# Moving the placing of the rows to mend from ahead of the second list's sort to behind the first step's scans

## What was changed

A new function `place_fix` holds lines 1774 to 1790 as they were. They are taken away from ahead of `sort_runs(1)`, and the function is called once, behind the scans of step 0, half 1. No instruction is added or dropped.

```diff
+            def place_fix():
+
+                dve.memset(fixs[:, :], 0.0)
+                dve.wait_ge(end_found, 16)
+                dve.tensor_scalar(e_(3), endf[:, :], 1.0, None, ALU.subtract)
+                dve.tensor_tensor(e_(4), e_(0), e_(2), ALU.is_equal)
...
+                dve.tensor_scalar(edge_i[:, 7:8], e_(7), SKIP, None, ALU.add).then_inc(fix_placed, 1)
+                flush()
...
-            dve.memset(fixs[:, :], 0.0)
-            dve.wait_ge(end_found, 16)
-            dve.tensor_scalar(e_(3), endf[:, :], 1.0, None, ALU.subtract)
-            dve.tensor_tensor(e_(4), e_(0), e_(2), ALU.is_equal)
...
-            dve.tensor_scalar(edge_i[:, 7:8], e_(7), SKIP, None, ALU.add).then_inc(fix_placed, 1)
-            flush()
...
                     edge_scans(k, u)
+                    if (k, u) == (0, 1):
+                        place_fix()
             with dve.Fori(STATIC_STEPS, steps) as k:
```

More of the change, by code:

```diff
@@ L1671, in heads @@
                 return v.rearrange("p t (h e) -> p t h e", e=EXPERTS)
+            def place_fix():
[3 more added lines that the diff above has]
+                dve.tensor_tensor(e_(4), e_(0), e_(2), ALU.is_equal)
+                dve.tensor_scalar(e_(5), e_(0), float(M), None, ALU.is_lt)
+                dve.tensor_scalar(e_(6), partf[:, :], 1.0, c_(4), ALU.add, ALU.mult)
+                dve.tensor_scalar(e_(7), partf[:, :], c_(5), None, ALU.mult)
+                flush()
+                dve.tensor_tensor(e_(4), e_(4), e_(5), ALU.mult)
+                dve.tensor_tensor(e_(6), e_(3), e_(6), ALU.is_lt)
+                dve.scalar_tensor_tensor(out=e_(7), in0=e_(3), scalar=-SKIP, in1=e_(7), op0=ALU.add, op1=ALU.add)
+                flush()
+                dve.tensor_tensor(e_(4), e_(4), e_(6), ALU.mult)
+                flush()
+                dve.tensor_tensor(e_(7), e_(7), e_(4), ALU.mult)
+                flush()
+                dve.tensor_scalar(edge_i[:, 7:8], e_(7), SKIP, None, ALU.add).then_inc(fix_placed, 1)
+                flush()
             def own_terms():
@@ L1771, in _ @@
             flush()
-            dve.memset(fixs[:, :], 0.0)
-            dve.wait_ge(end_found, 16)
-            dve.tensor_scalar(e_(3), endf[:, :], 1.0, None, ALU.subtract)
-            dve.tensor_tensor(e_(4), e_(0), e_(2), ALU.is_equal)
-            dve.tensor_scalar(e_(5), e_(0), float(M), None, ALU.is_lt)
-            dve.tensor_scalar(e_(6), partf[:, :], 1.0, c_(4), ALU.add, ALU.mult)
-            dve.tensor_scalar(e_(7), partf[:, :], c_(5), None, ALU.mult)
-            flush()
[L1782 to L1789, removed]
-            dve.tensor_scalar(edge_i[:, 7:8], e_(7), SKIP, None, ALU.add).then_inc(fix_placed, 1)
-            flush()
             steps = dve.value_load(cnti[0:1, 0:1], min_val=MIN_STEPS, max_val=COLS // (2 * T))
```

## The computation

```
h = (x_flat @ W_gat);  a_src, a_dst = sums of h * att per head
e     = leaky_relu(a_src[src] + a_dst[dst], 0.2)          # per edge and head
alpha = softmax of e over the edges with the same dst
agg   = segment_sum(h[src] * alpha, dst) + b_gat
scores = mean over heads of layernorm(agg);  top 2 of 4 experts, softmax weights
out   = sum over experts of weight * (gelu(x W1 + b1) W2 + b2)
```

## The kernel as it stood

| what | value |
|---|---|
| median of 3 runs | 3124.36 us (3124.16 to 3129.34) |
| profiled execution, its own time | 3121.95 us |
| its span | 3120.2 us |
| DVE busy | 1894.8 us, 61% |
| POOL busy | 1338.0 us, 43% |
| PE busy | 1012.3 us, 32% |
| chain that ended last, by engine | POOL 34%, DVE 21%, issue 14%, PE 12% |

### One profiled run, no edit

How to read it: one execution, slowest core, us unless ns; L and a number is a source line. 1 busy time by engine, 2 the same in 40 slices (tenths; PEclk the granted TensorE clock), 3 DMA queues, 4 the chain that set the end, 5 groups by cost and what they waited for, 6 DMA issues and landing times.

```text
span 3120.2 us, 21657 instructions
## 1 busy us (share of the span) xinstructions
PE 1012.3 (32%) x4867; PEld 680.5 (22%) x4867; DVE 1894.8 (61%) x3889; ACT 688.0 (22%) x1494; POOL 1338.0 (43%) x1344
## 2 busy tenths in 40 slices
PE   6777774999765007900741000000000000000000
PEld 3455442666544004600430000000000000000000
DVE  5999999997899771099995566111611111003788
ACT  3555552444333003300320000000000000000344
POOL 0000000000000027777047777777776777773750
PEclk9767775999877558955775555555555555555555
DMA  2222329822100101211111112112141221112567
GB/s 56 69 70 74 78 71 363 223 78 74 48 34 21 29 21 56 76 18 9 35 48 32 22 19 23 22 19 23 27 42 18 30 31 8 22 18 82 167 200 229
DMA packets 233361, 201.33 MB, mean 65 GB/s; under 512 B 76687, under 2 KB 181421, under 8 KB 232766
## 3 DMA queue, kind: packets, MB, share of 16 engines
q1 hardware_dynamic: 160112, 113.12, 13.3%
q0 software_dynamic: 49856, 44.80, 8.4%
q10 hardware_dynamic: 23314, 42.60, 3.9%
HBM read 93.52 MB, written 106.87 MB: 64 GB/s over the span
## 4 chain that ended last, share of the span: by engine, by line
POOL 34%; DVE 21%; issue 14%; PE 12%; DVEq 12%; DMA 4%; ACT 2%; SPq 0%; ACTq 0%; POOLq 0%
POOL sb_rows_g L695 29%; DVE sb_xi L1554 5%; DVE sb_xi L1561 4%; DVEq L1570 4%; POOL scr_adst_at_starts L699 4%; PE bank L924 4%; PE bank L914 3%; DVE sb_inv L1258 2%; DVEq L1289 2%; PE bank L840 2%; DVEq L1279 2%; DMA out_x<-sb_y_new 1%; PE bank L903 1%; DVE sb_stats L1231 1%; DVEq L1600 1%
## 5 line engine op out<-in xcount | busy, mean ns | idle before, releaser
L695 POOL DMA_INDIRECT sb_rows_g<-scr_node,sb_srcs x1024 | 1029.9, 1006 | 414.9 <-issue 311.7
L1561 DVE TENSOR_TENSOR sb_xi<-sb_xi 128x512 f32<-128x512 f32 (+2 forms) x852 | 429.1, 570 | 35.8 <-ACT sb_xi L1073 20.3
L1809 DVE TENSOR_TENSOR sb_score<-sb_rows_g,sb_df 128x256 f32<-128x256 f32 x16 | 7.0, 434 | 676.7 <-DMA sb_rows_g<-scr_node,sb_srcs 676.4
L903 PE MATMUL bank<-sb_ident,sb_xi 128*128 128x128 f32 x448 | 100.1, 412 | 532.9 <-DVE sb_xi L1555 327.9
L914 PE MATMUL bank<-sb_tnT_in,sb_w 128*128 128x512 f32 x512 | 246.2, 635 | 63.8 <-DVE sb_sinks L1657 37.7
L695 POOL DMA_INDIRECT sb_hid_y<-scr_level,sb_row_at x8 | 8.0, 995 | 597.9 <-DVE sb_row_at L1317 595.7
L924 PE MATMUL bank<-sb_w,sb_hid_y 128*128 128x128 f32 x2048 | 262.6, 282 | 0.0
L1554 DVE TENSOR_TENSOR sb_xi<-sb_xi 128x1024 f32<-128x1024 f32 (+2 forms) x258 | 243.5, 944 | 25.4 <-ACT sb_xi L1078 8.8
L1555 DVE TENSOR_TENSOR sb_xi<-sb_xi 128x1024 f32<-128x1024 f32 (+2 forms) x258 | 244.8, 949 | 0.0
L924 PEld LDWEIGHTS bank<-sb_w,sb_hid_y 128*128 128x128 f32 x2048 | 238.2, 192 | 29.0 <-issue 29.0
L1111 ACT ACTIVATE sb_ex<-sb_ex 128x512 f32<-128x512 f32 x16 | 10.1, 629 | 968.9 <-DVE sb_ex L1822 968.9
(11 more groups left out here) (334 smaller groups left out, 1660.1 us busy)
## 6 DMA issues: line engine op xcount, KB each, us to landing
scr_expert_out<-sb_y_new ACTq DMA_DIRECT2D x64, 512.0 KB, 3.7
sb_y_in<-scr_expert_out SPq DMA_DIRECT2D x32, 1024.0 KB, 6.7
scr_state<-sb_zeros POOLq DMA_DIRECT2D x6, 4096.0 KB, 55.8
sb_rows_g<-scr_node,sb_srcs POOLq DMA_INDIRECT x1024, 2.4
scr_state<-sb_state SPq DMA_DIRECT2D x16, 768.0 KB, 3.5
scr_tnT<-sb_tnT SPq DMA_DIRECT2D x34, 256.0 KB, 2.0
sb_tnT_in<-scr_tnT ACTq DMA_DIRECT2D x34, 256.0 KB, 2.7
sb_xa<-in_x SPq DMA_DIRECT2D x64, 128.0 KB, 2.6
```

The lines of the kernel that those rows point to most:

```text
L695: pool.indirect_dma_start(to, None, table, bass.IndirectOffsetOnAxis(ap=index, axis=0), **kw).then_inc(s, 16)
L903: last = pe.transpose(bank[b][:, m * P:(m + 1) * P], src[:, (4 * b + m) * P:(4 * b + m + 1) * P], ident[:, :])
L1561: last = dve.tensor_tensor(vb[:, :, d, :, c], va[:, :, d, :, 0], va[:, :, d, :, 1], ALU.min if c == d else ALU.max)
```

## Measured

New time over old: 0.9712, so faster.

The changed kernel takes 3035.95 us (median of 4 runs, 3034.35 to 3044.77) where the kernel before took 3126.85 (4 runs, 3124.16 to 3133.29): a ratio of 0.9712, interval 0.9687 to 0.9737, so 82 to 98 us less.

A forecast was written before the change was run, and what follows sets the result against it. POOL's queue was taken to set the time, with one wait of 103.1 us for DVE; 102.8 - 3 - 0.7 - 0 = 99.1 us off the profiled 3121.95, plus 2.4 for the median, gave 3025, range 3015 to 3037.

The forecast's parts named there:

- The chain: At step 1, POOL's wait of 103.14 us for DVE's line 1416 becomes a gap of 0.30: 102.8 us gained.
- DVE's shift: Ahead of the sort of list 2, memset, wait and eleven small instructions go; DVE's next work starts 140.9 us earlier.
- The first exchange: The sort's first exchange comes to PE at 1331.8; PE is free 9 us earlier.
- The lead that buys nothing: At step 1, DVE has sources ready some 38 us before POOL ends step 0; this gains nothing.
- The give-back: POOL's transfers beside DVE's compares: 3 us lost under line 1561, 0.7 under line 1601, no difference in step 0's gathers.
- The gather under scans: In step 0, one set of scans holds one gather for 3.32 us, 2.4 more.
- The rule on the shared read interface: Two-input DVE instructions contend with GpSimd reads, the second blocking; line 1561 could cost each scatter a whole compare, not 0.06 us.
- the rival built on the rule (a whole compare for each scatter): Scatters under line 1561 come every 1.94 us, the last some 40 us later; gain 62, time 3062, chance 0.07.
- The prediction's finer reading: Under line 1561, a scatter falling into step with four compares per two transfers goes from 1.29 to 1.31, 1.8 us in all.
- The other rivals: POOL stands still through long forms: 3140, chance 0.03. Shorter wait stays at step 1: 3046, 0.04. Nothing moves: 3124, 0.02.
- The sum: Whole kernel: 102.8 - 3 - 0.7 - 0 = 99.1 us gained, giving 3025.
- The moved lines: Behind the scans of step 0, half 1, they take 1.6 us (1.7 with memset), hidden under DVE's 32.28 us wait for rows.

The follow-up runs named there:

- e4: The changed kernel with the sort of list 2 held until POOL's queue has passed all 128 scatters; 3109.75 us, ratio to the kernel before 0.994.
- e5: The kernel before, lines left in place, with POOL's two border gathers issued behind 32 of the 128 scatters; 3032.54 us, ratio 0.9716.
- e3: The changed kernel with the sort of list 2 held until POOL's queue has passed 81 scatters; 3048.69 us.
- e1: The changed kernel run again, nothing altered; 3033.04 us, ratio to the kernel before 0.9722.
- e8: The changed kernel run again, nothing altered; 3029.13 us, ratio to the kernel before 0.9694.
- e6: The changed kernel with the sort of list 2 held until POOL's queue has passed 60 scatters; 3030.35 us, ratio to the kernel before 0.9707.
- e7: The changed kernel with place_fix moved behind all steps, ahead of the merge of the rows; 3038.12 us (one run).
- e2: The changed kernel with the sort of list 2 held until POOL's queue has passed 45 scatters; 3036.52 us.
- e9: The kernel before, lines left in place, with POOL's two border gathers issued behind 40 of the 128 scatters; 3021.95 us, ratio 0.9668.

## Afterwards

### Why the prediction was right

**The chain.** Right. POOL's wait of 103.1 us for line 1416 was the whole worth of the change; it became a gap of 0.30. e4 put most of it back by holding DVE alone, and e5 got it without moving the lines.

**DVE's shift.** 140.9 us predicted; the sort now starts 32.5 us behind the first scatter instead of 174.5, some 142. The register load's "issue" fell from 1.64 to 0.71, which is nearly all of the rest. The first exchange found PE free: it started at 1346.62, 6.95 us after PE's last work, where 9 were predicted.

**The lead that buys nothing.** Predicted 38 us, measured 48.8, mostly because POOL got 9 us later; e3 and e4 show that it is real.

**The give-back.** This term of the sum was mis-sized, and the reason for it mostly wrong. The prediction had 3 us for scatters under line 1561, 0.7 for line 1601 and nothing for step 0's gathers: 3.7. Measured: 7.0 up to the first rows and 169.9 - 168.0 = 1.9 in the gathers, 8.9. Line 1561 took about half a microsecond from the scatters, most of it from one (1.33). Line 1601 took 0.46, from the one scatter that it met (1.44). The rest, some 6 us, is lines 1554 and 1555: the scatter of 1.72, which started at 1321.80 when line 1601 was over (1321.37), four at 1.98, and the border gathers, 1.99 and 1.17 instead of 0.99 and 0.96. The step that failed was to carry over from gathers which compares do harm: "a gather beside lines 1554 and 1555 takes 0.95", so these were costed at nothing for scatters. Line 1601 was also read the wrong way round: it does not start inside the gather of 1.66, the gather starts at 1446.10 inside line 1601, which runs from 1445.65 to 1446.94. Which of the two starts inside the other is what sets the loss, as the next paragraph shows. The gather under scans (3.33 at 1466.00) came as foreseen.

**The rule on the shared read interface.** Not the form of the compare sets what a transfer loses, but how much of a compare is left when the transfer starts. DVE's rows of the changed kernel that go with POOL's above, two groups of line 1561 and four plain compares:

```profile
1275.96 2.50 DVE L1561 TENSOR_TENSOR sb_xi<-sb_xi 128x512 f32<-128x512 f32 x4
1278.88 5.07 DVE L1561 TENSOR_TENSOR sb_xi<-sb_xi 128x512 f32<-128x512 f32 x8 [0.43 <-issue]
...
1321.44 1.23 DVE L1554 TENSOR_TENSOR sb_xi<-sb_xi 128x1024 f32<-128x1024 f32 x1
...
1325.02 1.22 DVE L1555 TENSOR_TENSOR sb_xi<-sb_xi 128x1024 f32<-128x1024 f32 x1
1326.32 1.23 DVE L1554 TENSOR_TENSOR sb_xi<-sb_xi 128x1024 f32<-128x1024 f32 x1
1327.46 1.22 DVE L1555 TENSOR_TENSOR sb_xi<-sb_xi 128x1024 f32<-128x1024 f32 x1
```

The scatter at 1325.11 starts just inside line 1555 and ends at 1327.10, 0.86 us after that compare (1326.24). The one at 1321.80 ends 0.85 us after the line 1554 in which it started. The one at 1327.40 starts when line 1554 is nearly over, and loses almost nothing (0.99). Under line 1561 the scatters start 0.04 or 0.12 us ahead of a compare's end and lose nothing, as at 1278.41. Then DVE paused for 0.43 us, the next scatter (1279.70) started in the middle of a compare of line 1561, and it took 1.33. In the eleven traces, up to step 1, 79 scatters started with more than 0.135 us of a compare of these lines left, and each ended 0.85 to 0.86 us after that compare; of 721 that started with less left, 707 took under 1.0 us. Of 350 such gathers, each ended 0.81 to 0.83 us after it, but for one (0.86). The gather of 1.66 in the kernel before fits as well: it ended at 1447.76, 0.82 us after line 1601.

By the Trainium skill, SBUF — State Buffer, section "Who interferes with whom", a DVE instruction with two SBUF inputs contends with a GpSimd instruction that reads SBUF, and the second to issue blocks until the first is over. The trace agrees with that where a transfer starts inside a compare, in both forms. It does not where the compare is second: line 1555 at 1327.46, 0.06 us behind a scatter's start, took its 1.22 us all the same. So the rival built on the rule (a whole compare for each scatter) had the mechanism and not the size, 40 us expected and 7 found: beside line 1561 the scatters started where almost nothing of a compare was left. The prediction's finer reading named this ("a scatter that falls into this step too"), but no row of the kernel before showed it for scatters, so that part of the forecast was also luck.

**The other rivals.** POOL never stood still through the compares as a whole, and no shorter wait stayed in the changed kernel.

**The sum.** 99.1 predicted, 94.9 measured from the first scatter: the give-back's 5.2 us, less 1.0 that the stretch from step 1 on was shorter. The measured median lies 11 above 3025 and inside 3015 to 3037. Of the 11, 4 are this term; the others can only be laid to the scatter between executions, which the range took in by chance, having been made from other terms. The three pairs of medians (the result, e1 and e8) differ by 90.9, 92.4 and 98.2 us, on both sides of 94.9.

**The moved lines.** 1.61 us (1531.00 to 1532.61), hidden, as predicted.

### What to carry to other kernels

A wait that stands early in an engine's queue costs not its own length but what it holds back behind it; here 139 us of idle DVE were worth 103 because the next engine's idle time was that long, and the other 36 had no buyer. Before moving code, ask whether the thing waited for can be fetched earlier: two gathers placed ahead in POOL's queue gave the same gain. And when two engines that took turns are made to overlap, price the overlap with the very pairs of operations that will meet, and ask which of a pair starts inside the other: the same compares cost the gathers almost nothing and every third scatter 1 us, by the moment at which the transfers came.

### What the runs showed of the hardware that I had not expected

- Contention between DVE's compares and POOL's indirect transfers goes by the moment at which a transfer starts, as shown above. The durations fall into rhythms. Gathers: 1.06 and 0.95 in turn beside line 1561 (four instructions in the time of two gathers), 0.94 beside lines 1554 and 1555. Scatters: 0.98 beside line 1561, and 0.98, 0.98, 1.98 beside lines 1554 and 1555: three with their gaps take 4.87 us, the time of two pairs of compares (2.435 each). Beside gathers it was DVE that gave way: line 1555 took 1.28 instead of 1.22 and a pair of compares 2.495, which is two gathers. That two rhythms lock is argued and not shown, since no run set them one by one. Beside the short form of line 1561 a gather can be held longer, 1.72 us in most runs and 3.05 in e6 and e7; why is open.
- An increment placed behind the 60th scatter in POOL's queue (e6) released DVE at 1215.30, when POOL was at its 48th; the 60th started at 1230.62. In e2 and e3 it was twelve scatters as well, in e4 nine. POOL's queue is thus some twelve indirect transfers, 15 us, ahead of their execution, and such a mark tells when they are queued, not when they run. DVE's row:

```profile
1215.30 1.29 DVE L1563 TENSOR_TENSOR sb_xi<-sb_xi 128x512 f32<-128x512 f32 x2 [29.86 <-POOLq L746]
```

- In every run but e5 and e9, one pause of 2.96 us stands among the scatters, some 149 us behind the first, which the trace lays to nothing ("issue"). In those two, where the border gathers stand earlier in POOL's queue, the longest gap between scatters is 0.3: part of what these two gain is this pause. Why is open.
